# A third staging buffer for weight chunks, and a loop of eight steps written out

**Profile.** The page is one execution under the profiler, slowest core; times in us unless marked ns, Lnnn a source line. Parts: engine busy times, 40 slices in busy tenths (PEclk is TensorE's granted clock), DMA queues, the critical chain, the costliest instruction groups (busy, mean ns, idle before and its releaser), DMA issues.

```text
span 744.2 us, 22239 instructions
## 1 busy us (share of the span) xinstructions
PE 725.4 (97%) x6434; PEld 604.3 (81%) x6435; DVE 381.2 (51%) x1077; ACT 455.2 (61%) x1013; POOL 385.8 (52%) x429
## 2 busy tenths in 40 slices
PE   8899999998999999999999999999999999999996
PEld 6677676776888888888888888888888887788885
DVE  5788888887853333333333333333333333333566
ACT  4888888887455554555455545545554554665575
POOL 2888887885377774233343334333433333333487
PEclk9999999999999999999999999999999999999999
DMA  7788888885699994333443344334433443453754
GB/s 245 231 282 282 274 273 273 284 274 154 143 307 280 274 254 114 73 52 57 69 71 51 57 68 71 51 57 69 71 53 57 67 64 50 67 59 60 210 158 142
DMA packets 143934, 106.94 MB, mean 144 GB/s; under 512 B 79864, under 2 KB 133008, under 8 KB 143888
## 3 DMA queue, kind: packets, MB, share of 16 engines
q1 hardware_dynamic: 130592, 88.59, 44.4%
q0 software_dynamic: 13296, 17.77, 14.4%
HBM read 49.88 MB, written 42.88 MB: 125 GB/s over the span
## 4 chain that ended last, share of the span: by engine, by line
PE 82%; DMA 4%; POOL 4%; DVE 4%; issue 3%; ACT 3%; SPq 1%; DVEq 0%; POOLq 0%; ACTq 0%
PE bank L734 31%; PE bank L753 31%; PE bank L603 5%; PE bank L784 4%; PE bank L770 4%; DMA region<-in_ffn 3%; PE bank L594 3%; POOL weights L1331 2%; PE bank L674 2%; PE bank L688 2%; DVE region L1201 1%; POOL region L1419 1%; DMA region<-in_wqkvT 1%; ACT region L828 1%; PE bank L636 1%
## 5 line engine op out<-in xcount | busy, mean ns | idle before, releaser
L841 ACT ACTIVATE region<-bank,b 128x256 f32<-128x256 f32 (+1 forms) x448 | 202.8, 453 | 240.3 <-PE bank L734 188.6
L1201 DVE TENSOR_TENSOR region<-region 128x512 bf16<-128x512 f32 (+1 forms) x224 | 145.6, 650 | 224.6 <-ACT region L828 224.2
L734 PE MATMUL bank<-region,weights 128*128 128x256 bf16 x2256 | 254.6, 273 | 1.9 <-issue 0.7
L753 PE MATMUL bank<-weights,region 128*128 (+1 forms) x2208 | 250.9, 273 | 0.5
L734 PEld LDWEIGHTS bank<-region,weights 128*128 (+1 forms) x2256 | 218.2, 98 | 33.3 <-issue 6.5
L753 PEld LDWEIGHTS bank<-weights,region 128*128 128x128 bf16 x2208 | 213.7, 98 | 28.6 <-DVE region L1201 1.4
L1397 POOL DMA_INDIRECT residual_rows<-region,row_slot x71 | 114.3, 1609 | 136.9 <-DVE region L1243 119.7
L828 ACT ACTIVATE region<-region 128x512 bf16<-128x512 f32 (+1 forms) x224 | 131.7, 588 | 5.5 <-PE bank L753 3.7
L1382 POOL TENSOR_SCALAR row_slot<-mark,const 128x1 int32<-128x1 f32 x71 | 23.4, 335 | 123.7 <-DMA residual_rows<-region,row_slot 83.5
L1368 POOL DMA_INDIRECT slot_rows_split<-region,slot_i x64 | 65.6, 1025 | 28.2 <-issue 19.2
L1331 POOL TENSOR_TENSOR weights<-region,weights 128x1152 f32 (+1 forms) x32 | 76.1, 2378 | 3.1 <-ACT weights L851 3.1
(11 more groups left out here) (145 smaller groups left out, 613.0 us busy)
## 6 DMA issues: line engine op xcount, KB each, us to landing
region<-in_ffn SPq DMA_DIRECT2D x32, 576.0 KB, 4.4
slot_rows_split<-zero SPq DMA_DIRECT2D x31, 286.5 KB, 4.3
region<-token_rows_split SPq DMA_DIRECT2D x16, 512.0 KB, 5.7
region<-residual_rows SPq DMA_DIRECT2D x27, 256.0 KB, 5.8
region<-b_with_shared SPq DMA_DIRECT2D x40, 128.0 KB, 3.2
region<-in_xT SPq DMA_DIRECT2D x16, 256.0 KB, 4.5
region<-in_x SPq DMA_DIRECT2D x32, 128.0 KB, 4.2
token_rows_split<-region SPq DMA_DIRECT2D x32, 128.0 KB, 4.1
```

The source lines that it names most:

```text
L734: mm = pe.matmul(H[f % 4][:, 0:TILE], weights(part * ALL_W + c * FF + f * P, P), XT[p][:, xpart * KC + c, :], start=(m == 0 and c == 0), s ...
L753: mm = pe.matmul(Y[h][:, 0:D], src[:, f, h * P:(h + 1) * P], w2, start=(f == 0 and part == 0 and src is hh), stop=(f == FC - 1 and src is hl))
L841: act.activation(hf[f // 2 % 2][:, f % 2, columns(n)], H[f % 4][:, 0:width], ACT.Gelu_apprx_tanh, bias=bias).then_inc(s_g, 1)
L1201: dve.tensor_tensor(hl[:, 2 * g:2 * g + 2, columns(n)], hf[g % 2][:, :, columns(n)], hh[:, 2 * g:2 * g + 2, columns(n)], ALU.subtract).the ...
```

**Old kernel.**

- time, median of 3: 750.82 us (748.54 to 750.86)
- profiled execution, its time: 746.07 us
- span of the profiled execution: 744.2 us
- PE busy: 725.4 us, 97%
- ACT busy: 455.2 us, 61%
- POOL busy: 385.8 us, 52%
- DVE busy: 381.2 us, 51%
- loads of weight chunks, issue to landing: 32 of 576 KB, median 4.4 us

**Computes.**

```python
q = softmax(q, axis=-1) * HEAD_DIM ** (-0.5); k = exp(k)      # 16 heads of 16, buckets of 64 tokens
context = exclusive_cumsum_over_buckets(einsum('bhnsd,bhnse->bhnde', b_k, b_v))
attn = einsum('bhnsd,bhnde,bhns->bhnse', b_q, context, 1 / max(den, 1e-6))
x = layernorm(x + attn @ W_out.T)
sel_w, sel_idx = top_k(softmax(x @ router_w.T + router_b), 2)
y = ffn(x, shared) + sum(sel_w * ffn(x, expert[sel_idx]))     # ffn: gelu(x @ w1.T + b1) @ w2.T + b2
out = layernorm(x + y)
```

**Change tried.** A third staging buffer is added. It lies over `wout_rows` and `wout_f`, the float32 copies of W_out, which are read only in step 1, and runs 128 columns past them, so the region grows by 128 columns. The load of chunk t+1 now waits for the low part of chunk t-2, one step earlier than before; the first load into the third buffer also waits until W_out has been split (`s_wsp`) and the router's product with it has been made (`s_rwp`). The loop of three passes is gone on all engines: every one of the 36 steps is written out with constant addresses and constant waits. The order of instructions in a step stays.

```diff
--- before.py
+++ after.py
@@ -59,7 +59,7 @@
 ALL_W = (EXPERTS + 1) * EW
 W_CHUNKS = TILES
 CHUNK = ALL_W // W_CHUNKS
-REGION = 14592
+REGION = 14720
 SCRATCH = 8192
 NEG = -0.5
 EPS = 1e-5
@@ -158,8 +158,11 @@
         attn = [carve("A", D) for _ in range(2)]
         attnT = [[carve("A", D, HALF) for _ in range(2)] for _ in range(2)]
         s = [carve("A", RW) for _ in range(2)]
+        wout_at = at["A"]
         wout_rows = carve("A", KC * D).rearrange("p (c n) -> p c n", c=KC)
         wout_f = carve("A", KC * D).rearrange("p (c n) -> p c n", c=KC)
+        at["A"] = max(at["A"], wout_at + CHUNK)
+        stage.append(region[:, wout_at:wout_at + CHUNK])
         rwc = carve("A", KC * EXPERTS).rearrange("p (c e) -> p c e", c=KC)
         n_te = TILES * EXPERTS
         qmax = carve("A", HEADS)
@@ -214,7 +217,7 @@
         s_const, s_wq, s_w0, ld_b2s = sem("s_const"), sem("s_wq"), sem("s_w0"), sem("ld_b2s")
         s_init, s_wqh, s_passed = sem("s_init"), sem("s_wqh"), sem("s_passed")
 
-        ld_xT, ld_xr, ld_w = sems("ld_xT", 2), sems("ld_xr", 4), sems("ld_w", 2)
+        ld_xT, ld_xr, ld_w = sems("ld_xT", 2), sems("ld_xr", 4), sems("ld_w", 3)
         s_wsp0 = sem("s_wsp0")
         s_wf, s_wsp, s_b2t, st_b2, s_aTl = sem("s_wf"), sem("s_wsp"), sem("s_b2t"), sem("st_b2"), sem("s_aTl")
         st_res, st_rows, st_zero = sems("st_res", 4), sems("st_rows", 2), sem("st_zero")
@@ -286,12 +289,7 @@
         def steps_A(eng, step):
 
 
-            for t in range(BT - 1):
-                step(t, t)
-            with loop(eng, BT - 1, TILES - 1, BT) as t0:
-                for j in range(BT):
-                    step(t0 + j, (BT - 1 + j) % BT)
-            for t in range(TILES - 1, TILES + A_LAG):
+            for t in range(TILES + A_LAG):
                 step(t, t % BT)
 
         def half_of(k):
@@ -365,28 +363,22 @@
                 if live(t, 0):
                     wait(sp, s_res, t - 3)
                     sp.dma_start(xr[k % 4][:, 0:D], one(x_v, t)).then_inc(ld_xr[k % 4], 16)
-                if k % 2 == 0 and live(t, -2) and (isinstance(t, int) or k < BT - 2):
+                if k % 2 == 0 and live(t, -2):
                     wait(sp, s_xl, t)
-                    src = xT_d[:, :, (t + 2) * P:(t + 4) * P] if isinstance(t, int) else \
-                        xT_d[:, :, bass.ds((t + 2) * P, TILE)]
-                    sp.dma_start(xT[half_of(k + 2)], src).then_inc(ld_xT[half_of(k + 2)], 16)
-                if isinstance(t, int) and t == 0:
+                    sp.dma_start(xT[half_of(k + 2)], xT_d[:, :, (t + 2) * P:(t + 4) * P]).then_inc(ld_xT[half_of(k + 2)], 16)
+                if t == 0:
                     sp.dma_start(stage[0], ffn_d[0]).then_inc(ld_w[0], 16)
                     sp.dma_start(b2s[:], b2_d[EXPERTS:EXPERTS + 1, :].rearrange("a n -> (a n)").partition_broadcast(EXPERTS))\
                         .then_inc(ld_b2s, 16)
                     sp.dma_start(b2t[:], b2_d[0:EXPERTS]).then_inc(ld_b2s, 16)
                     sp.dma_start(b1[:], b1_d).then_inc(s_w0, 16)
-                if not isinstance(t, int) and k == BT - 2:
-
-                    wait(sp, s_xl, t, alone=True)
-                    sp.dma_start(xT[0], xT_d[:, :, bass.ds((t + 2) * P, TILE)]).then_inc(ld_xT[0], 16)
                 if live(t, 4):
                     wait(sp, s_x2l, t - 3)
                     sp.dma_start(one(tok_v, t - 4), x2s[k % 2]).then_inc(st_rows[k % 2], 16)
                     wait(sp, s_x2, t - 3)
                     sp.dma_start(one(res_v, t - 4), x2[k % 4]).then_inc(st_res[k % 4], 16)
                 if live(t, 0):
-                    if isinstance(t, int) and t == 0:
+                    if t == 0:
                         sp.wait_ge(s_zero, 1)
                         sp.dma_start(res_d[N_TOK:N_TOK + 2 * P].rearrange("(h p) n -> p h n", p=P),
                                      zero[:, 0:2 * D].rearrange("p (h n) -> p h n", h=2)).then_inc(st_zero, 16)
@@ -394,12 +386,15 @@
                     part = zero_v[:, t * ZERO:t * ZERO + width] if isinstance(t, int) else \
                         zero_v[:, bass.ds(t * ZERO, width)]
                     sp.dma_start(part, zero[:, 0:width]).then_inc(st_zero, 16)
-                if isinstance(t, int) and t == 2:
+                if t == 2:
                     sp.wait_ge(s_b2t, 1)
                     sp.dma_start(b2_sum_d, b2t[:]).then_inc(st_b2, 16)
                 if live(t, -1):
-                    wait(sp, s_wl, t)
-                    sp.dma_start(stage[(k + 1) % 2], one(ffn_d, t + 1)).then_inc(ld_w[(k + 1) % 2], 16)
+                    if t == 1:
+                        sp.wait_ge(s_wsp, 1)
+                        sp.wait_ge(s_rwp, 1)
+                    wait(sp, s_wl, t - 1)
+                    sp.dma_start(stage[(t + 1) % 3], ffn_d[t + 1]).then_inc(ld_w[(t + 1) % 3], 16)
 
             def tiles_of(view):
                 return view.rearrange("(t h p) n -> t p h n", h=2, p=P)
@@ -439,12 +434,7 @@
                 sp.wait_ge(s_ext, 3 * (n - 1))
                 sp.dma_start(mark[p][:, 0:1, :], single_mark[n - FULL]).then_inc(ld_mark[p], 16)
 
-            for t in range(BT):
-                step(t, t)
-            with loop(sp, BT, TILES - BT, BT) as t0:
-                for k in range(BT):
-                    step(t0 + k, k)
-            for t in range(TILES - BT, TILES + A_LAG):
+            for t in range(TILES + A_LAG):
                 if t == TILES:
 
                     sp.wait_ge(s_xl, TILES)
@@ -642,18 +632,18 @@
                     for g in range(KC):
                         mm = pe.transpose(ATT[:, g * P:(g + 1) * P], attn[k % 2][:, g * P:(g + 1) * P], ident)
                     mm.then_inc(s_attnT, 1)
-                if isinstance(t, int) and t == 1:
+                if t == 1:
                     pe.wait_ge(s_rwc, 1)
                     project(R0_PS, 0, D, RW).then_inc(s_r0, 1)
                 if live(t, 0):
                     wait(pe, s_xl, t + 1)
                     wait(pe, s_qsub, t)
-                    if not (isinstance(t, int) and t < 2):
+                    if t >= 2:
                         wait(pe, s_rx, t)
-                    q_end = D if isinstance(t, int) and t == 0 else RW
+                    q_end = D if t == 0 else RW
                     project(Q[:, 0:q_end], k, 0, q_end).then_inc(s_q, 1)
                     wait(pe, s_vc, t)
-                    if isinstance(t, int) and t == 0:
+                    if t == 0:
                         keep_busy(8)
                         pe.wait_ge(s_init, 2)
                         project(KV[:, 0:D], k, RW, RW + D)
@@ -847,11 +837,11 @@
 
             def high_weights(t, k):
 
-                wait(act, ld_w[k % 2], loads(t, k, 2, 1))
-                act.activation(w_part(t, 0), stage[k % 2], ACT.Copy).then_inc(s_wh, 1)
+                act.wait_ge(ld_w[t % 3], 16 * (t // 3 + 1))
+                act.activation(w_part(t, 0), stage[t % 3], ACT.Copy).then_inc(s_wh, 1)
 
             def step(t, k):
-                if isinstance(t, int) and t == TILES + 2:
+                if t == TILES + 2:
 
                     act.wait_ge(s_w0, 16)
                     act.wait_ge(s_res, TILES)
@@ -865,12 +855,12 @@
                     wait(act, s_attnT, t - 1)
                     wait(act, s_wo, t - 3)
                     act.activation(attnT[0][k % 2], ATT[:, 0:D], ACT.Copy).then_inc(s_aTe, 1)
-                if isinstance(t, int) and t == TILES:
+                if t == TILES:
                     high_weights(TILES - 1, BT - 1)
-                if isinstance(t, int) and t == TILES + 1:
+                if t == TILES + 1:
                     act.activation(warm[:], const[:, C_NEG:C_NEG + 1], ACT.Gelu_apprx_tanh)
                 if live(t, -1):
-                    split_x(t + 1, (k + 1) % BT if isinstance(t, int) else k + 1)
+                    split_x(t + 1, (k + 1) % BT)
                 if live(t, 0):
                     wait(act, s_qsub, t + 1)
                     wait(act, s_eqT, t - 1)
@@ -894,9 +884,9 @@
                     act.activation(x2s[o][:, 0:D], s[o][:, 0:D], ACT.Identity, bias=shift[o], scale=rstd[o])\
                         .then_inc(s_x2h, 1)
                 if live(t, 0):
-                    if isinstance(t, int) and t == 1:
+                    if t == 1:
                         high_weights(0, 0)
-                    if not (isinstance(t, int) and t in (0, TILES - 1)):
+                    if t not in (0, TILES - 1):
                         high_weights(t, k)
 
             split_x(0, 0)
@@ -1328,10 +1318,10 @@
 
             def low_weights(t, k):
                 wait(pool, s_wh, t + 1)
-                pool.tensor_tensor(w_part(t, 1), stage[k % 2], w_part(t, 0), ALU.subtract).then_inc(s_wl, 1)
+                pool.tensor_tensor(w_part(t, 1), stage[t % 3], w_part(t, 0), ALU.subtract).then_inc(s_wl, 1)
 
             def step(t, k):
-                if isinstance(t, int) and t == 3:
+                if t == 3:
```

**Effect.** Change in run time: -0.64%.

The changed kernel took 744.59 us (median of 11 runs, 743.37 to 746.79), the kernel before 750.17 us beside it (11 runs, 748.54 to 750.86). The ratio is 0.9936, with a 95% interval of 0.9922 to 0.9950: faster by 0.64%, or 4.8 us; the medians themselves differ by 5.6 us. The two profiled executions show none of it: they took 746.11 us and 746.07 us, with spans of 744.3 us and 744.2 us. So the first question is where the two traces differ.

The account below looks back on a forecast made before the run. TensorE's own work was taken to bound the attention stage, at 4.97 us a step. Of some 5 us of excess 3 were expected back, nothing lost later: 750.8 - 3.0 = 747.8 us, range 744.5 to 751.5.

Parts of the forecast that it names:

- TensorE's own pace, 4.97 us a step, as the floor: Attention stage: where nothing else ends last, projections follow each other at 4.97 us, all matmuls of a step in a row.
- The gain of 4.7 us at most in 25 steps: Attention stage: 25 steps at 5.16 us against 4.97 us, so at most 4.7 us there, some tenths more outside.
- from step 4 on ScalarE no longer waits for chunks: Staging in the attention stage: loads start about 5 us earlier, more than the longest wait of 2.1 us, ending those waits.
- most of its 18.3 us of waiting was slack: ScalarE's casts in the attention stage: waits for chunks sum to 18.3 us in 19 places, mostly eating only ScalarE's slack.
- the first steps stay as they were: Start of the attention stage: waits remain, as the third buffer awaits W_out's split and chunk 3 the bias table; no size.
- the shares of the two parts: Attention stage: earlier loads and written-out steps both help; 3 of some 5 us expected back, no separate sizes given.
- the passes of the loop: Attention stage: writing out removes three passes of the loop's end and register arithmetic seen as small issue gaps; no size.
- the cost of more code is under 1 us: Written-out steps of the attention stage: more code has to be fetched, a cost taken to be under 1 us.
- The feared way to a slower kernel: Attention stage: loads meet token stores and code fetching, some 0.15 us in each of 32 steps, 755.6 us; slower 0.13.

**Why the prediction had the direction right, and what it mis-sized.**

**Main cause.** In the attention stage TensorE's own work is 4.98 us a step. With the third buffer and the steps written out, nearly every step runs at that pace: from step 4 to step 32 of the stage, 28 steps took 137.9 us in each of three profiles of the changed kernel, and 141.0 and 139.5 us in two of the kernel before. With two buffers a step waits now and then for a weight chunk that lands late, and the steps jump between 4.25 and 6.6 us. With the loop kept and four buffers, no step after the start waits for a chunk, and the step at each of the two jumps back takes 5.5 us, which costs 0.8 us in all. On one chip the whole change took 744.85 us beside 746.73 us before, the steps written out with two buffers took 747.23 us, and the loop kept with four buffers 746.56 us. So neither part alone brings a gain in the time. That more buffers alone bring none is only in part due to the loop's ends: that kernel also started later.

**Right: TensorE's own pace, 4.97 us a step, as the floor.** The changed kernel runs 27 steps at 4.96 us each, against 5.16 us before. The gain of 4.7 us at most in 25 steps was read from one profile, and that profile was long: the second one of the kernel before has 1.5 us less in its 28 steps.

**Right: from step 4 on ScalarE no longer waits for chunks, and most of its 18.3 us of waiting was slack.** After 36 us it waited 12.6 us for chunks before and not at all afterwards, while 28 steps became shorter by only 1.7 to 3.1 us. When each load of a two-buffer kernel was issued later by one GpSimd instruction, the waits grew by 7.6 us and the kernel by 2.1 us, and not by the 10 us that a closed ring of load, cast and low part would have given.

**Wrong: that the first steps stay as they were.** The prediction saw that the third buffer has to wait until W_out is split, and put no cost to it. The load of chunk 2 went from 19.57 to 21.61 us, and the fourth step from 30.84 to 32.19 us. With the third buffer first used for chunk 3 the kernel took 743.68 us beside 745.55 us, and its expert stage started at 175.1 us and not at 176.4 us. That term was left out of the sum; it measured 1.9 us in the medians, and between 0.4 and 1.3 us in the profiles.

**Wrong: that the shares of the two parts add up.** The prediction laid part of the excess to the loads and part to the passes of the loop, as two separate gains. Written out with two buffers, the kernel took 746.93 us beside 747.42 us (ratio 1.0003); with the loop kept and a third buffer 746.86 us (ratio 1.0000). The traces offer this for it: more buffers in the loop win about 1 us in the 28 steps (138.8 and 139.3 us, against 139.5 and 141.0 us) and lose 1.2 to 1.9 us by a later step 4. The removed loop ends are worth 0.4 us each when the steps are even, and nothing that can be seen when late chunks make them jump (139.7 and 140.9 us). That a late chunk hides a loop's end behind the same wait would explain it, and no run shows it. The sum also counted three passes, and only two of the three ends show a longer step.

**Not contradicted: the cost of more code is under 1 us, and the loads do no harm.** The instruction queues moved 0.70 MB, before 0.58 MB, and no step after step 4 is longer than 5.18 us. The written-out steps with two buffers were within 1.6 us of the kernel before, a bound on the cost of code and the gain from the loop's ends together. The feared way to a slower kernel, loads that collide with stores and code, did not come about: a load took 4.5 to 4.9 us to land, before 4.3 to 4.4 us, and nobody waited for it after the start. The Trainium skill (Runtime: NRT & Kernel Launch, Instruction fetch mechanics) states that a taken branch whose target is not in the part of the code already fetched has to wait for a fetch. The long steps at the two jumps back, 5.55 and 5.51 us, and none where the loop is left, agree in sign, and no run here shows that fetching filled the gaps.

**The size.** 3.0 us was forecast. The three comparisons of the same two kernels gave ratios of 0.9936, 0.9968 and 0.9977, that is 4.8, 2.4 and 1.7 us (differences of medians: 5.6, 2.6 and 1.9 us). The changed kernel's median hardly moved (744.59, 745.55, 744.85 us); the kernel before went from 750.17 to 748.12 to 746.73 us. So the first gain was large because the kernel before was slow at that time, by about 2 to 3 us that no profile caught. The forecast time started from that slow time (750.8 us), so the changed kernel's usual time came out 3.2 us below it and 0.1 us inside the low edge of the range; that it stayed inside is luck. In the other comparisons less came back than the 3.0 us: 2.4 and 1.7 us, after what the start takes. In the profiles the expert stage starts at 175.5 to 176.4 us, before at 177.1 to 178.2 us, 1.5 us earlier on average. That a stage with two buffers passes slower transfers on to the time, and one with three doesn't, would explain the slow executions of the kernel before. It is argued and not shown: no profile of such an execution exists, and the cause stays open.

**What to carry to other kernels.**

When two small disturbances fall on the same steps of a pipeline whose slowest engine is nearly full, removing one may bring nothing until the other is gone too. Look at the length of each step, not at the sum of waits, and at the start of the stage too, where a change can lose what it wins in the steps. A buffer laid over data that is still in use is not free at the start: give it to a chunk that is loaded after the data is dead, here one chunk later, for a median 1.9 us lower. A sum of waits of an engine with slack (18.3 us here) says little about the gain (1.7 to 4.8 us).

**What the runs showed of the hardware that was not expected.**

A profile can hide a gain as large as this one. Two executions of the same kernel differed by 1.67 us in their first 18 expert matmuls, by a granted clock of 0.57 in one and 1.00 in the other, after almost the same busy time of TensorE (1.96 and 1.83 us of 4). A jump back of the loop of eight steps cost about 0.4 us (40.2 us for eight steps and 39.8 us without), and leaving the loop showed no such step. And the same pair of kernels gave 4.8, 2.4 and 1.7 us at three times, the last two on different chips, more than the interval of one comparison lets expect: 0.9950, the upper end of the first, lies below 0.9955, the lower end of the second.
